# Second attention of a two-layer block: position values copied into the output's order by ScalarE, and added in wide operations by VectorE

**Trace summary.** How to read it: one execution, slowest core, us unless ns; L and a number is a source line. 1 busy time by engine, 2 the same in 40 slices (tenths; PEclk the granted TensorE clock), 3 DMA queues, 4 the chain that set the end, 5 groups by cost and what they waited for, 6 DMA issues and landing times. The chain is left out here.

```text
span 1789.1 us, 54459 instructions
## 1 busy us (share of the span) xinstructions
PE 1428.0 (80%) x20654; PEld 1187.0 (66%) x20655; DVE 1215.3 (68%) x3797; ACT 772.2 (43%) x1433; POOL 437.5 (24%) x453
## 2 busy tenths in 40 slices
PE   5998998389999915887878777777778569999998
PEld 3777777388998914676767666656667456666665
DVE  4777777546666634787868786877776666666665
ACT  3555555233333313444445444544444334554443
POOL 1355454730000033333333333332410000000000
PEclk8999999589999957788888887988898769999999
DMA  2222221362222256555555454555552033333333
GB/s 84 72 73 75 78 70 45 106 78 68 68 70 67 59 108 116 102 110 96 101 93 102 95 104 95 99 100 93 99 90 45 2 106 123 113 106 106 107 121 104
DMA packets 145526, 158.78 MB, mean 89 GB/s; under 512 B 16500, under 2 KB 99444, under 8 KB 145224
## 3 DMA queue, kind: packets, MB, share of 16 engines
q1 hardware_dynamic: 127656, 132.89, 32.6%
q0 software_dynamic: 9248, 19.25, 4.8%
q10 hardware_dynamic: 8448, 4.20, 0.8%
HBM read 112.80 MB, written 43.45 MB: 87 GB/s over the span
## 5 line engine op out<-in xcount | busy, mean ns | idle before, releaser
L2048 PE MATMUL d_bank<-d_prod,d_w_f 128*128 128x512 f32 x320 | 164.8, 598 | 0.0
L1426 DVE TENSOR_TENSOR c_att<-c_bank,c_pos 32x64 f32<-32x64 f32 x512 | 127.9, 250 | 45.5 <-PE c_bank L1616 23.1
L1535 PEld LDWEIGHTS c_bank<-c_q_ops,c_k_ops 96*128 96x128 bf16 x4096 | 127.4, 99 | 28.4 <-issue 18.0
L971 PE MATMUL e_bank<-w_w,e_hT 128*128 x1152 | 142.8, 278 | 0.2 <-DVE e_hT L928 0.2
L928 DVE TENSOR_SCALAR e_hT<-e_bank,w_b 128x256 f32<-128x256 f32 x288 | 119.4, 477 | 33.0 <-PE e_bank L48 33.0
L1836 ACT ACTIVATE d_hid<-d_bank 128x512 f32<-128x512 f32 x160 | 93.9, 596 | 108.5 <-PE d_bank L48 106.6
L971 PEld LDWEIGHTS e_bank<-w_w,e_hT 128*128 128x128 f32 x1152 | 137.5, 195 | 0.4 <-issue 0.4
L46 PE MATMUL d_bank<-d_xT_h,d_w_h 128*128 128x512 f32 x192 | 137.6, 717 | 0.0
L1269 ACT ACTIVATE c_sc<-c_bank 128x512 f32<-128x512 f32 x128 | 76.3, 596 | 136.6 <-PE c_bank L1544 136.1
L1204 POOL DMA_INDIRECT c_y<-y_slots,c_slot_i x128 | 124.4, 972 | 43.2 <-issue 41.5
L350 POOL DMA_INDIRECT x_slots<-a_xr,a_slot_i x128 | 125.6, 981 | 36.7 <-issue 34.8
(11 more groups left out here) (343 smaller groups left out, 3655.9 us busy)
## 6 DMA issues: line engine op xcount, KB each, us to landing
d_gate_rows<-d_gate_parts SPq DMA_DIRECT2D x128, 256.0 KB, 5.6
c_k_ops<-c_k_parts SPq DMA_DIRECT2D x96, 256.0 KB
c_q_ops<-c_q_parts SPq DMA_DIRECT2D x96, 128.0 KB, 3.6
e_xs<-x_slots SPq DMA_DIRECT2D x72, 128.0 KB, 2.1
y_slots<-e_y SPq DMA_DIRECT2D x72, 128.0 KB, 1.8
c_k_parts<-c_k_p SPq DMA_DIRECT2D x16, 512.0 KB
a_ctx_f<-in_ctxT SPq DMA_DIRECT2D x16, 256.0 KB, 2.8
x<-in_x SPq DMA_DIRECT2D x16, 256.0 KB, 3.0
```

The costliest lines, as they stand in the source:

```text
L971: ins = pe.matmul(ps_y[1 - par][:, half * D:(half + 1) * D], hT[:, 1 - par, c, half * P:(half + 1) * P], w2[:, bass.ds(e * (FC * D) + c * ...
L1426: ins = dve.tensor_tensor(att[k * SQ:(k + 1) * SQ, bs, t], out[:, k // 2, :, t], pos[u * SQ:(u + 1) * SQ, :, k, bs].rearrange("p t b -> p ...
L1535: pe.matmul(out[:, b // 2, h, :, b % 2], k_ops[:, par, h, bb * 2 * S:(bb + 1) * 2 * S], q_ops[:, par, h, bb // 2, t0:t0 + QT, bb % 2], sta ...
L2048: pe.matmul(ps_out[par][:], w_f[:, at:at + D], prod[:, b, :], start=u == 0, stop=u == UNITS - 1).then_inc(m["prod_free"], 1)
```

**Starting point.**

- median of 3 runs: 1793.85 us (1791.23 to 1794.28)
- profiled execution: 1791.14 us, span 1789.1 us
- PE busy, share of the span: 1428.0 us, 80%
- DVE: 1215.3 us, 68%
- ACT: 772.2 us, 43%
- GpSimd: 437.5 us, 24%
- additions of the positions (DVE, L1426): 512 operations, 127.9 us
- position copies (ACT, L1282): 16 operations, 592 ns each

**Task.**

```python
A = jnp.einsum('bhtd,bhsd->bhts', q, k)
Brel = jnp.einsum('bhtd,tsd->bhts', q, pos_k)
scores = (A + Brel) / math.sqrt(DK)
neg = jnp.finfo(scores.dtype).min
m = mask[:, None, :, :] == 0
scores = jnp.where(m, neg, scores)
attn = jax.nn.softmax(scores, axis=-1)
attn = jnp.where(m, 0.0, attn)
x = jnp.einsum('bhts,bhsd->bhtd', attn, v)
x = x + jnp.einsum('bhts,tsd->bhtd', attn, pos_v)
x = x.transpose(0, 2, 1, 3).reshape(b, -1, F)
return x @ Wo.T + bo
```

**Patch.**

`pos` takes the layout of `att`: a head group on each 32 partitions, batch and position along the columns. ScalarE fills it with sixteen copies for each supertile, one for each head group and block of 16 positions, from 32 partitions of the bank to 32 partitions of `pos`, 128 columns each. VectorE then adds, for each half, four operations of 256 columns. The semaphores and their order stay.

```diff
-        pos = sb("pos", [P, S // 4, HP // 2, BPS])
+        pos = sb("pos", [P, BPS, S])
...
                     act.wait_ge(m["pos_done"], n + 1)
                     if since(n, 1):
                         act.wait_ge(m["added"], 2 * n)
-                    act.activation(pos[:].rearrange("p t k b -> p (t k b)"), ps_z[:], ACT.Copy).then_inc(m["pos_ready"], 1)
+                    for k in range(HP // 2):
+                        for u in range(S // QT):
+                            src = ps_z[u * SQ:(u + 1) * SQ, :].rearrange("p (t k b) -> p b t k", k=HP // 2, b=BPS)[:, :, :, k]
+                            ins = act.activation(pos[k * SQ:(k + 1) * SQ, :, u * QT:(u + 1) * QT], src, ACT.Copy)
+                    ins.then_inc(m["pos_ready"], 1)
...
                     for k in range(HP // 2):
                         out = ps_o[2 * (k % 2) * SQ:(2 * (k % 2) + 1) * SQ, :].rearrange("p (j b t) -> p j b t", j=2, t=S)
-                        for u in range(S // QT):
-                            t = slice(u * QT, (u + 1) * QT)
-                            ins = dve.tensor_tensor(att[k * SQ:(k + 1) * SQ, bs, t], out[:, k // 2, :, t],
-                                                    pos[u * SQ:(u + 1) * SQ, :, k, bs].rearrange("p t b -> p b t"), ALU.add)
+                        ins = dve.tensor_tensor(att[k * SQ:(k + 1) * SQ, bs, :], out[:, k // 2, :, :],
+                                                pos[k * SQ:(k + 1) * SQ, bs, :], ALU.add)
                     ins.then_inc(m["added"], 1)
```

**Effect.** Run time went down by 0.96%.

The changed kernel takes 1774.28 us (median of 4 runs, 1773.91 to 1781.37); the kernel before, run beside it, 1793.55 us. The ratio is 0.9904, with a 95% interval of 0.9878 to 0.993: about 1% faster, 19 us of medians. The time lies 3 us under the range given (1777 to 1800), and the gain is over twice the one forecast.

What follows compares the result with a forecast made beforehand. The prediction took DVE and PE to alternate in the second attention, no engine full. 0.75 us gained per supertile, 12 us over 16, about half taken off, left 7 us: 1787 us, 8 times in 10 between 1777 and 1800.

Steps and rivals of the forecast that it cites:

- The prices of the operations: Second attention: 0.265 us per 128-column ACT copy, 4.2 us for sixteen; 0.45 us per 256-column DVE addition, 1.8 us a half.
- The first additions end 1.2 us later: Sixteen copies ahead of DVE's first additions move their end from 1018.0 to 1019.2 us, delaying PE's second half.
- The second additions end 1.2 us earlier, which ends PE's wait at the maxima and gives 0.75 us in each supertile: 1.2 us lost, 2.4 saved on DVE; PE reaches its subtraction at 1025.1 us instead of 1025.85.
- Half is taken off, since PE will wait longer for the query loads: At the next supertile's head PE already waits 0.90 us, probably for that load; 12 us of gain becomes 7.
- the sum: The forecast's addition of durations along the DVE, ACT and PE path of one supertile, 0.75 us gained, over 16 supertiles.
- the wait of 1.95 us in one supertile: PE's idling while the second additions hold up DVE's copy of the maxima, 1.95 us in the supertile used.
- the 12 us expected from the shorter path: Gain at PE's subtraction in the second attention, 0.75 us in each of 16 supertiles, before about half is taken off.

**Why the prediction was wrong.**

**The main cause.** The gain stands for the most part where VectorE stood still at the branch of its loop (14.0 us in five passes), and where the changed kernel shows no such stall (0.7 us). The loop covers two supertiles in a pass. In the kernel before VectorE stood still for 2.7 to 3.0 us behind each branch back, for no engine, and PE waited behind it for VectorE's copy of the maxima, which PE subtracts from the scores (2.24 to 2.88 us each time, 12.8 us together). The queue of instruction transfers q14 brought 24 packets between 795 and 1200 us. The change takes 48 additions out of a pass (the trace has 312 records of VectorE from one branch to the next before, 264 after); VectorE's waits for no engine at the copy of the maxima are then 0.7 us in sum, the longest 0.3 us, and q14 brings nothing in that stretch. Supertiles with the branch (measured from one start of PE's value product to the next) became 2.66 us shorter on the mean, those between them 0.08 us longer: 13.3 of the 16.6 us that the second attention gained between its first and last value product. With 24 additions fewer in a pass, all from the first or all from the second half of the batches (288 records), the stalls were still there, 3.8 to 4.0 us each, the 24 packets too, and the kernels took 1799.3 and 1796.6 us against 1790.1 us of the kernel before.

What is not shown: the stall was never taken away or put back by itself. A kernel with the wide additions and 48 idle instructions in a pass, or one with the narrow additions and 48 fewer instructions of other kinds, would do that; it was not tried. That the gain stands where the stall stood is measured. That the stall went because VectorE's loop became shorter is argued from the six traces and not shown: with 288 and 312 records in a pass there are the stall and q14's 24 packets, with 264 neither, and no run lies between. What makes VectorE stand still there, and what q14's packets have to do with it, no run shows; in the pass above one of them starts within the stall (992.6 us) and one 0.7 us behind its end (995.2 us).

**Step by step.**

- *The prices of the operations.* A copy of 128 columns was put at 0.265 us, an addition of 256 columns at 0.45 us. They take 0.268 and 0.418 us. Right.
- *The first additions end 1.2 us later.* Measured from the start of the position copy they end at 6.25 us instead of 4.95, 1.3 us later. Right. With the wide additions and one copy in place of the sixteen (position values left out) they ended at 2.4 us, and the kernel took 1753.7 us: the copies' time is on the path.
- *The second additions end 1.2 us earlier, which ends PE's wait at the maxima and gives 0.75 us in each supertile.* This step failed. Counted from the start of the position copy, the second additions ended at 11.25 us instead of 11.65 in the supertiles without the branch, 0.4 us earlier and not 1.2 (0.7 us on the mean of twelve supertiles). PE's waits at the maxima did go (32.3 us before, none after), but in the supertiles without the branch the whole came to 0.08 us of loss, where single intervals scatter by some 2 us. Three things took the gain. PE's second half of the value product ran at a lower clock: 3.68 us where it had taken 2.13, at a granted clock of 0.50 against 1.00, in the supertile at 1013.5 us; PE had waited 2.13 us for ScalarE's copies a little before. The half at the full clock had a wait of 1.93 us right ahead of it too, so what set the two apart is not shown. On the mean of the five supertiles without the branch the product took 3.18 us (granted clocks 0.98, 0.51, 0.50, 0.72 and 0.50), not 2.39 (1.00 in four, 0.56 in one), so 0.8 us were lost. PE began it 1.3 us later. And PE's waits for no engine inside its groups of scores (at the products of queries and keys) rose from 3.8 to 9.8 us between 745 and 1370 us. With the sixteen copies the width of the additions made no visible difference between the branches: 45.49 us with all of them wide, 45.60 with all of them narrow. With one copy and wide additions it was 43.93: the copies took back what the wide additions alone would bring.
- *Half is taken off, since PE will wait longer for the query loads.* The direction was right: PE's waits for no engine at the first product of the groups rose from 2.5 to 7.8 us (745 to 1370 us), about 0.4 us in each supertile, near the 0.3 us taken off. With one copy in place of the sixteen they rose to 16.3 us.
- *What was missing in the sum.* This is the other step that failed, and it put the time under the range. The sum had no term for a wait with the releaser "issue" on VectorE, 14.0 us in five pieces of nearly 3 us, one at each branch back; it stands at the other end of the supertile from the lines that the change touches. The five intervals that held it became 13.3 us shorter when it went. The sum also took the wait of 1.95 us in one supertile for the wait in all sixteen. It stood in ten of the supertiles between 745 and 1370 us; the other five of PE's fifteen waits for the maxima, 12.8 of 32.3 us, stood behind VectorE's stall.

So the forecast was faster, and it was faster, by another road: that the sign was right is luck. Of the 12 us expected from the shorter path nothing could be seen in the supertiles without the branch, and 13 us that the sum did not have came from the branch.

Granted clock and busy time at the second half of the value product, changed kernel, then the kernel before (window us, length, PE, PEld, DVE, ACT, POOL busy, PEclk, DMA share, GB/s):

```profile
1014.00:1017.00 3.00, 3.00 (x62) 3.00 (x58) 1.17 (x4) 0.82 (x2) 1.16 (x1) 0.50 1.04 118
```

```profile
1018.00:1021.00 3.00, 2.90 (x85) 2.72 (x86) 2.29 (x9) 0.71 (x2) 1.75 (x2) 1.00 1.08 127
```

**What to carry to other kernels.**

When a change alters the number of instructions in an engine's loop, compare the "issue" waits behind the branch and the packets of the instruction queues before summing durations: here the five intervals with such a stall became 13.3 us shorter in sum, and the five between them, with the same work saved, 0.4 us longer. The stall need not shrink with the count in proportion; here half of the reduction (288 records in a pass for 312) left it at 3.8 to 4.0 us, where it had been 2.7 to 3.0 us. And take the parts of a periodic kernel apart by their place in the loop: the mean over all supertiles hid that the ones without the branch had hardly changed.

**What the runs showed of the hardware.**

- VectorE's loop of 264 recorded instructions in a pass ran with no packet on q14 from 795 to 1200 us (two kernels), and with no wait for no engine over 0.3 us at the branch; with 288 or 312 (two kernels each) there were 24 packets and a stall of 2.7 to 4.0 us in each pass.
- An addition of 64 columns on 32 partitions took 250 ns, and sixteen of them 4.20 us, with the positions read at a stride and from other partitions each time; with them contiguous and four in turn on the same partitions it took 210 ns, and sixteen 2.52 us. Four additions of 256 columns took 1.71 us.
- PE's 64 products of a half took 2.13 us at a granted clock of 1.00 and 3.68 us at 0.50. PE had waited 1.93 us right before the first and 2.13 us shortly before the second.
